# A graph attention layer with a routed feed-forward: two edge passes and the softmax between them become one block

**Trace summary.** How to read it: one execution, slowest core, us unless ns; L and a number is a source line. 1 busy time by engine, 2 the same in 40 slices (tenths; PEclk the granted TensorE clock), 3 DMA queues, 4 the chain that set the end, 5 groups by cost and what they waited for, 6 DMA issues and landing times. The chain is left out here.

```text
span 2209.3 us, 34997 instructions
## 1 busy us (share of the span) xinstructions
PE 1891.0 (86%) x8866; PEld 1456.6 (66%) x8866; DVE 1437.9 (65%) x3316; ACT 1154.9 (52%) x2196; POOL 1226.7 (56%) x1110
## 2 busy tenths in 40 slices
PE   0779994999999999995818999999999999659593
PEld 0556763888888888883316888888888888525361
DVE  3767554777777777774526777777777777447522
ACT  2342224666666666663116777666666676324220
POOL 0000114677777777773335888888878887522121
PEclk9988666999999999997959999999999999879796
DMA  5623335555555555555245777777777777736133
GB/s 141 190 74 88 102 98 158 157 166 175 150 171 170 154 181 154 166 176 169 111 142 125 144 147 146 145 146 143 145 143 144 145 145 142 164 133 192 52 114 120
DMA packets 212241, 316.39 MB, mean 143 GB/s; under 512 B 60157, under 2 KB 117725, under 8 KB 211657
## 3 DMA queue, kind: packets, MB, share of 16 engines
q0 software_dynamic: 77840, 194.90, 38.0%
q1 hardware_dynamic: 130969, 115.76, 17.8%
q10 hardware_dynamic: 3360, 4.88, 0.7%
HBM read 222.95 MB, written 92.01 MB: 143 GB/s over the span
## 5 line engine op out<-in xcount | busy, mean ns | idle before, releaser
L1098 POOL DMA_INDIRECT sums<-edge_v_sum_out,edge_v_out_at x160 | 270.2, 1689 | 74.3 <-issue 48.7
L1431 PE MATMUL edge_v_pL<-edge_v_w_hi,edge_v_hid_hi 128*128 128x512 f32 x640 | 263.9, 412 | 4.3 <-DVE edge_v_hid_lo L1279 4.3
L1431 PE MATMUL edge_k_pL<-edge_k_w_hi,edge_k_hid_hi 128*128 128x512 f32 x640 | 263.2, 411 | 3.0 <-DVE edge_k_hid_lo L1279 3.0
L1432 PE MATMUL edge_k_pL<-edge_k_w_lo,edge_k_hid_hi 128*128 128x512 f32 x640 | 253.5, 396 | 0.0
L1433 PE MATMUL edge_v_pL<-edge_v_w_hi,edge_v_hid_lo 128*128 128x512 f32 x640 | 253.4, 396 | 0.0
L1432 PE MATMUL edge_v_pL<-edge_v_w_lo,edge_v_hid_hi 128*128 128x512 f32 x640 | 253.3, 396 | 0.0
L1433 PE MATMUL edge_k_pL<-edge_k_w_hi,edge_k_hid_lo 128*128 128x512 f32 x640 | 253.1, 396 | 0.0
L1105 POOL DMA_INDIRECT logits<-edge_k_out,edge_k_out_at x160 | 182.1, 1138 | 55.7 <-issue 42.3
L1065 POOL DMA_INDIRECT edge_k_table<-first_layer_k,edge_k_src_at x160 | 168.3, 1052 | 69.0 <-issue 54.0
L1065 POOL DMA_INDIRECT edge_v_table<-first_layer_v,edge_v_src_at x160 | 167.1, 1044 | 64.5 <-issue 49.1
L1165 ACT ACTIVATE edge_k_hid<-edge_k_pH,edge_k_be_col,edge_k_g_col 128x512 f32<-128x512 f32 x160 | 124.1, 777 | 147.3 <-PE edge_k_pH L1418 147.3
(11 more groups left out here) (417 smaller groups left out, 4761.3 us busy)
## 6 DMA issues: line engine op xcount, KB each, us to landing
tokens<-edge_k_clear SPq DMA_DIRECT2D x40, 260.0 KB
node_drow<-dst_rows POOLq DMA_DIRECT2D x40, 256.0 KB, 3.7
edge_v_drow<-dst_rows SPq DMA_DIRECT2D x40, 256.0 KB, 6.5
edge_k_ef<-in_edge_attr SPq DMA_DIRECT2D x40, 250.0 KB
edge_v_ef<-in_edge_attr SPq DMA_DIRECT2D x40, 250.0 KB
sums<-node_zero SPq DMA_DIRECT2D x2, 2992.0 KB
outp_sums<-sums SPq DMA_DIRECT2D x20, 265.6 KB
expert_out<-ffn_y SPq DMA_DIRECT2D x17, 256.0 KB
```

What stands on the lines that cost most here:

```text
L1098: pool.indirect_dma_start(out=dram.sums[t % SUM_TABLES], out_offset=where, in_=sum_out[:, t, :], in_offset=None, compute_op=ALU.add).then_ ...
L1431: pe.matmul(pL[t % 2][:, :], hi, w2_hi[:, c, :], start=(c == 0), stop=False)
L1432: pe.matmul(pL[t % 2][:, :], hi, w2_lo[:, c, :], start=False, stop=False)
```

**Starting point.**

- time, median of 3 runs: 2211.14 us (2203.62 to 2212.39)
- the profiled execution, its own time: 2211.05 us
- its span in the trace: 2209.3 us
- busy TensorE, VectorE, ScalarE, GpSimd: 86%, 65%, 52%, 56%
- last matmul of the keys: at 1015 us of the span
- first values multiplied by an exponential: at 1180.80 us

**Reference program.**

```
x: (1250, 512); src, dst: (20000,), dst sorted; edge_attr_128: (20000, 128); all float32
h = layernorm(x)
_mlp(x, W1, b1, g, be, W2, b2): relu(_ln(x @ W1 + b1) * g + be) @ W2 + b2
kv_in = concatenate([h[src], edge_feat])                     # 20000 x 640
k = _mlp(kv_in, hk_...); v = _mlp(kv_in, hv_...); q = _mlp(h, hq_...)   # 16 heads of 32
logits = sum(q[dst] * k, -1) / sqrt(32)
ex = exp(logits - segment_max(logits, dst)[dst])
out = segment_sum(ex / segment_sum(ex, dst)[dst] * v, dst)
out = _mlp(concatenate([out, h]), no_...) + h
x = x + out
x = x + ffn(layernorm(x))      # 8 experts, one for each row, gelu, 512 -> 256 -> 512
```

**Change tried.** One function `edges` replaces the two edge passes and the softmax block. Its pipeline runs over 80 supertiles, 40 of keys and then 40 of values, so the first layers of the first value supertiles run beside the last key supertiles. At the seam each engine runs a function `between()` with the softmax and the `h` parts. Tiles of the softmax share memory with weights loaded later, `h_part` and `hT` with the query tiles. The output network's vectors are summed and centred inside two of the late key supertiles, and its weights are loaded early in the keys. The split of the edge rows of the first layer's weights moves to the preparation. The tables `h` and `residual` are gone: the residual is made in the node output, where ScalarE computes `x * (1 + rstd) - mean * rstd` and GpSimd adds `b2`.

```diff
+        def rolled(eng, step, between):
+            def pair(i, loop_net=None):
                 for s in range(2):
                     def at(n):
                         k = i + (s + n) // 2
-                        if isinstance(i, int) and not 0 <= k < PAIRS:
+                        if loop_net:
+                            return k, (s + n) % 2, loop_net
+                        if not 0 <= k < 2 * PAIRS or (2 * i + s == SUPERS and n < 0):
                             return None
-                        return k, (s + n) % 2
+                        return k, (s + n) % 2, "kv"[k >= PAIRS]
                     for t in range(SUPER):
-                        step(t, at)
+                        step(t, at, isinstance(i, int) and (i, s) == (PAIRS, 0))
             for i in (-2, -1, 0, 1):
                 pair(i)
             with eng.Fori(2, PAIRS - 2) as i:
+                pair(i, "k")
+            for i in (PAIRS - 2, PAIRS - 1):
                 pair(i)
-            for i in (PAIRS - 2, PAIRS - 1, PAIRS):
+            between()
+            pair(PAIRS)
+            with eng.Fori(PAIRS + 1, 2 * PAIRS - 2) as i:
+                pair(i, "v")
+            for i in (2 * PAIRS - 2, 2 * PAIRS - 1, 2 * PAIRS):
...
+            def between():
+                for t in range(SUPER):
+                    sp.wait_ge(out_done[t], 16 * SUPERS)
+                sp.dma_start(place, dram.logits.rearrange("(p j) f -> p j f", p=P)).then_inc(place_in, 16)
+                for n in range(SUPER):
+                    load_hT(n)
+                for n in range(T):
+                    store_part(n)
+                    if n + SUPER < T:
+                        load_hT(n + SUPER)
...
             def load_experts():
+                sp.wait_ge(exps_stored, 32)
+                sp.wait_ge(part_done, T + 1)
+                sp.dma_start(late.w2[:, :, :], w["no_W2"].rearrange("(r p) n -> p r n", p=P)).then_inc(late.experts_in, 16)
...
+            def step(t, at, after_softmax):
                 if t == 0:
                     each(load_src_at, at(4))
                     each(load_side_at, at(2))
                     each(load_out_at, at(0))
-                    if values:
-                        each(load_drow, at(2))
+                    each_of("v", load_drow, at(2))
                     if at(2):
                         each(load_ef, at(4))
-                    if not values:
-                        if at(2) and not at(3):
-                            load_late()
-                        if at(0):
-                            clear_tokens(*at(0))
-                    elif at(2) and not at(3):
+                    each_of("k", clear_tokens, at(0))
+                    if is_supertile(at(1), 2):
+                        load_late()
+                    if at(2) and not at(3):
                         load_experts()
...
+            def between():
+                for t in range(SUPER):
+                    scatter(*LAST_KEYS, t)
+                for t in range(SUPER):
+                    gather_table(PAIRS + 1, 1, "v", t)
+                pool.wait_ge(exps_stored, 32)
+                for s in range(2):
+                    for t in range(SUPER):
+                        gather_side(PAIRS, s, "v", t)
+            def step(t, at, after_softmax):
+                if at(0) and at(0)[2] == "v" or at(-1) and at(-1)[2] == "v":
                     each(scatter, at(-1 if t < 3 else 0), (t + 1) % SUPER)
                     for u in range(2):
-                        if t < 2:
+                        if t < 2 and not after_softmax:
                             each(gather_table, at(3), 2 * t + u)
-                        else:
+                        elif t >= 2 and not after_softmax:
                             each(gather_side, at(1), 2 * (t - 2) + u)
                 elif t == 0:
...
+            def sum_vectors(rows):
+                act.wait_ge(late.centring_in, 32)
+                for r in rows:
+                    act.activation(late.vectors()[r], late.vectors()[r], ACT.Copy, accum_out=late.mean[:, r:r + 1])\
+                       .then_inc(late.summed, 1)
...
+            def take_part(n):
+                if n >= SUPER:
+                    act.wait_ge(part_stored[n % SUPER], 16 * (n // SUPER))
+                act.wait_ge(part_done, n + 2)
+                act.activation(h_part[0:R, n % SUPER, 0:D], pPart[(n + 1) % 2][0:R, :], ACT.Copy).then_inc(part_taken, 1)
...
+            def between():
+                act.wait_ge(hid_lo_ready, 2 * (SUPERS + 1))
+                act.dma_start(hid[:, :, :], w["hv_W2"].rearrange("(r p) n -> p r n", p=P)).then_inc(w2_in, 16)
+                act.wait_ge(logits_ready, SUPERS)
+                act.activation(h_part[:, SUPER - 1, 0:D].rearrange("p (c r) -> p c r", c=KC),
+                               late.b2v_col[:, :].unsqueeze(2).to_broadcast([P, KC, P]), ACT.Copy).then_inc(bias_v_ready, 1)
+                act.wait_ge(w2_in, 32)
+                act.wait_ge(second_done, EDGE_TILES)
+                act.activation(w2_hi[:, :, :], hid[:, :, :], ACT.Copy).then_inc(w2_hi_ready, 1)
+                act.wait_ge(part_done, 1)
+                act.activation(late.bias_part[:, :], pPart[0], ACT.Copy).then_inc(part_taken, 1)
+                for n in range(8):
+                    take_part(n)
+                for half in range(2):
+                    act.wait_ge(less, half + 1)
+                    piece = slice(half * SPAN // 2, (half + 1) * SPAN // 2)
+                    act.activation(exps[:, piece, :], exps[:, piece, :], ACT.Exp, scale=HEAD ** -0.5).then_inc(exps_ready, 1)
+                    act.wait_ge(exps_ready, half + 1)
+                    act.dma_start(dram.expo.rearrange("(p j) f -> p j f", p=P)[:, piece, :], exps[:, piece, :]).then_inc(exps_stored, 16)
+                for n in range(8, T):
+                    take_part(n)
...
+                if is_supertile(at(0), SUPERS - 4):
+                    sum_vectors(range(2 * t, 2 * t + 2) if t < 3 else range(6, 2 * KC + 1))
+                    if t == 3:
+                        less_mean()
+                if is_supertile(at(0), SUPERS - 3):
+                    centre_vectors(range(2 * t, 2 * t + 2) if t < 3 else range(6, 2 * KC + 1))
...
+            def between():
+                multiply_query(*LAST_KEYS, 3)
+                add_heads(*LAST_KEYS, 3)
+                write_destinations(*LAST_KEYS)
+                add_bias(*LAST_KEYS)
+                dve.wait_ge(w2_hi_ready, 2)
+                dve.wait_ge(second_done, EDGE_TILES)
...
+                dve.tensor_tensor(w2_lo[:, :, :], hid[:, :, :], w2_hi[:, :, :], ALU.subtract).then_inc(weights_split, 1)
+                link(dve.memset(apart, NEG))
+                link(dve.memset(ahead, NEG))
+                dve.wait_ge(place_in, 16)
+                link(dve.tensor_copy(dest.unsqueeze(2), place[:, :, HEADS:HEADS + 1]))
+                link(dve.tensor_tensor(apart[:, 1:SPAN], dest[:, 1:SPAN], dest[:, 0:SPAN - 1], ALU.not_equal))
...
+                for k, mask in enumerate((lead, trail)):
+                    for h in range(HEADS):
+                        s = dve.scalar_tensor_tensor(out=best[:, h, :], in0=mask, scalar=carry_in[:, k, h:h + 1],
+                                                     in1=best[:, h, :], op0=ALU.add, op1=ALU.max)
+                    link(s)
+                for half in range(2):
+                    piece = slice(half * SPAN // 2, (half + 1) * SPAN // 2)
+                    dve.tensor_tensor(exps[:, piece, :], place[:, piece, 0:HEADS], best[:, :, piece].rearrange("p h j -> p j h"),
+                                      ALU.subtract).then_inc(less, 1)
...
+            def part_of_value_bias():
+                pe.wait_ge(bias_v_ready, 1)
+                pe.wait_ge(late.centred, 2 * KC + 1)
+                bias_v = h_part[:, SUPER - 1, 0:D].rearrange("p (c r) -> p c r", c=KC)
+                for c in range(KC):
+                    mm = pe.matmul(pPart[0], bias_v[:, c, :], late.w1[:, c, :], start=(c == 0), stop=(c == KC - 1))
+                mm.then_inc(part_done, 1)
+            def part_of_h(n):
+                pe.wait_ge(hT_in[n % SUPER], 16 * (n // SUPER + 1))
+                if n >= 1:
+                    pe.wait_ge(part_taken, n)
+                to = pPart[(n + 1) % 2][0:R, :]
+                pe.matmul(to, one[:, :], late.b1[0:1, :], start=True, stop=False)
+                for c in range(KC):
+                    mm = pe.matmul(to, hT[:, n % SUPER, c * R:(c + 1) * R], late.w1[:, KC + c, :], start=False, stop=(c == KC - 1))
+                mm.then_inc(part_done, 1)
+            def between():
+                pe.wait_ge(one_ready, 1)
+                part_of_value_bias()
+                for n in range(4):
+                    part_of_h(n)
+                pe.wait_ge(ends_ready, 4)
+                pe.wait_ge(hid_ready, KC * (SUPERS + 1))
+                for k in range(4):
```

(173 more changed lines are left out.)

533 lines of the change are left out of this document (186 added, 347 removed).

**Estimate beforehand.** TensorE, never idle inside the passes, was taken as the bound, leaving the gain to the seam: 9 + 73 = 82 us instead of 163, 81 won, some 3 lost, 2211 - 78 = 2133 us, between 2115 and 2153.

**Outcome.** Faster: a run takes 2.7% less time than it did.

| | before | after |
|---|---|---|
| median time | 2211.37 us (2203.62 to 2212.39, 4 runs) | 2147.21 us (2143.17 to 2157.74, 4 runs) |
| ratio, 95% interval | | 0.9727 (0.9692 to 0.9763) |
| the profiled execution: time, span | 2211.05, 2209.3 us | 2157.74, 2156.0 us |

The change makes the kernel faster by 2.7%, 64 us by the medians.

A forecast was written before the change was run, and what follows sets the result against it.

The forecast's parts named there:

- TensorE is full inside the passes and stays so: Key and value passes: TensorE busy 100 us in 100 us, its matmuls left as they are, so the gain lies elsewhere.
- The way to slower that the prediction named: Value supertiles: shared tiles and more waits cost 2.3 us in each of 40, 92 us lost, about 2225 us; slower 0.02.
- The seam costs 82 us instead of 163: Between keys and values: 9 us of moved work before the seam plus 73 us after the last key matmul, gain 81.
- The 21 us of VectorE's update were GpSimd's additions beside it: Last softmax update before the change: its 21 us were GpSimd's additions, now gone, so VectorE ends before the h parts.
- TensorE's parts end behind the softmax at the seam: At the seam: h parts take about 40, then 7 and 24 us; softmax's VectorE work ends earlier, exponentials gathered at 73.
- About 3 us for ScalarE's sums and the added work in the node output: Key supertile and node output: ScalarE's sums and added GpSimd work together take some 3 us from the gain.

**Why the prediction was right in the main, and where it was off.**

The main cause of the measured gain is the seam between keys and values: from the 36th to the 46th supertile the kernel before took 322.9 us and the changed one 240.1 and 240.6 us in two traces, 82 to 83 us less, of which 64 us reach the median (2211.37 to 2147.21 us). The prediction had said 2133 us, 14 us too low, with 81 us won at the seam and 3 us lost elsewhere.

- *TensorE is full inside the passes and stays so.* Right: 35 key supertiles took 563.7 us before, 564.5 and 563.9 after; 33 value supertiles 615.0 before, 615.2 in one trace after and 621.1 in another. The way to slower that the prediction named, 2.3 us more for each value supertile, happened only in small: three supertiles of one trace took some 2 us more each, with ScalarE waiting for gathered exponentials, and none in the other trace.
- *The seam costs 82 us instead of 163, of them 9 of moved work and 73 from the last key matmul to the first values.* Right, and not by errors that cancelled: 9.4 us of work moved ahead of the last key matmul, the logits were loaded 17 us after it (18 forecast), the first four `h` parts were done after 40 (40), the last after 69 (71), and the first multiplication by an exponential came after 73 (73). The gain comes in three pieces. With only the residual moved to the node output the stretch fell by 30 us, from 322.9 to 292.6: VectorE's last update beside the softmax took 4.82 instead of 21.13 us, and the values' block began 31 us sooner after the last key matmul; 16 us of that are the update, the rest a block end that comes sooner without the stores of the residual. One block with an emptied pipeline reached 265.7 us, another 27 us. That piece holds the block ends, the reloaded weights and the reordered softmax together; it wasn't split further. The overlap of the last keys with the first values gave the last 25 us.
- *The 21 us of VectorE's update were GpSimd's additions beside it.* Right. The run with only the residual moved took the additions away together with the loads and stores of the residual, but the trace of the kernel before tells them apart: its first update, nearly over when those additions began at 1083.5 us, had taken 4.82 us, and each of the 16 instructions of the second (1.32 us on average, 0.3 before) lasted as long as the one GpSimd addition beside it (1.26 to 1.35 us). The prediction gave no price to the stores. The Trainium skill says on this, in "SBUF — State Buffer", "SBUF: two separate sides", that VectorE and GpSimd share a pair of ports as "an exclusive lock, not a bandwidth split", also for a VectorE instruction with two SBUF inputs; the trace agrees: these updates read two, and they went one for one with the additions.
- *TensorE's parts end behind the softmax at the seam.* Right in sum, too simple as a cause. Both chains end together: with 18 us of TensorE's work left out the stretch fell by 3.8 us only, and the first value then waited 8 us for its gathered exponentials, which were used 70.5 us after the last key matmul instead of 72.8. The 73 us can't be cut much from one side.
- *About 3 us for ScalarE's sums and the added work in the node output.* This is the term that was mis-sized. The last stretch, with the node output, grew by 11 us (229.0 to 240.2 and 240.4), 8 of them already with the residual alone moved, and with ScalarE's scaling and GpSimd's addition left out it was 231.4 us. The node output is a chain of small dependent steps. Ten scalings of 0.8 us on ScalarE stand among its roots, for which VectorE waited 2.5 us longer in sum, and beside GpSimd's additions of 1.26 us VectorE's steps of the inverse root took 2 to 6 us longer in sum (11.9 us without, 13.9 and 17.7 in two traces with). The rest of the 9 us isn't traced to an instruction. The prediction gave all of it 3 us together with ScalarE's sums, without reading that chain; the key supertiles around those sums took 0.3 us more at most.
- *No term for the first stretch.* Preparation and node tables took 362.6 us before and 362.9 to 374.9 in the five traces of the new block's kernels, 366.0 with the residual alone. About 2 us are in all five (the first transposes of the node tables start at 64.0 to 64.4 us instead of 62.1), where the split of the edge weights now stands. The rest scatters by 12 us between traces of one design. In the new block's five traces it goes with the granted clock, which over 200 to 320 us was 0.81 in the shortest, 0.77 to 0.78 in three and 0.74 in the longest; but the kernel before had 0.73 and the short 362.6 us, so the clock alone doesn't explain it, and it stays open. It is enough to account for most of what is left between 82 us at the seam and 64 in the median, but with one trace of before that can't be shown.

So 81 us forecast and 82 measured at the seam, 3 forecast and 11 measured in the node output, some 7 more in the first stretch by one pair of traces, the last piece being open.

**What to carry to other kernels.**

Where two passes with a full bottleneck engine are joined by a serial stage, cost the joint from the last instruction of that engine in one pass to its first in the next, and list every chain that must end there: here the overlap, the residual's work and traffic, and the block end with what was reordered around it were worth 25 to 30 us each. Work that is moved away from such a joint isn't free where it lands: in a chain of small dependent steps, an instruction on an engine that is busy for a small share can still stand in front of the awaited one, as the 2 us of scaling and adding for each of ten tiles did, which cost 9 us in all. And when one engine is relieved at a joint of two balanced chains, expect the other chain's wait to come out, and little time to be won.

**What the runs showed of the hardware.**

A VectorE group of 16 instructions with two SBUF inputs took 21.13 us beside GpSimd's additions and 4.82 us without them, a factor of 4.4. The two engines took turns, one instruction each: 16 updates of 1.27 to 1.42 us beside additions of 1.26 to 1.35 us, so that the short instruction paid the length of the long one each time. The other way round it held too: the one addition that began inside a VectorE subtraction of 5.48 us, which reads two tiles as well, took 5.45 us. In the kernel before:

```profile
1087.79 1.26 POOL L1545 TENSOR_TENSOR soft_h<-soft_h,late_b 125x512 f32<-125x512 f32 x1
...
1105.15 5.48 DVE L1614 TENSOR_TENSOR soft_expo<-soft_place,soft_best 128x2560 f32<-128x2560 f32 x1
...
1106.31 5.45 POOL L1545 TENSOR_TENSOR soft_h<-soft_h,late_b 125x512 f32<-125x512 f32 x1
```

And traces differ most in the node stage with its many short matmuls: its end moved by 12 us between kernels that are the same there, while 35 key supertiles moved by less than 1.
